# One block for constants and token embedding, in groups of eight tiles

## What was changed

The blocks of constants and embedding become one. Small vectors, bins, w2 and the first quarter of the tokens are loaded first, the large weights and the other tokens after them. Groups have eight tiles instead of four, and the loop is unrolled. The bias of the similarities is added by a matrix product of a row of ones with the repeated bias, into the same PSUM bank; similarities are 64 columns wide instead of 128. The weight transposes stand behind the similarities of group 0, and ScalarE copies them out. VectorE now shifts group g before it weighs group g-1. The set of ScalarE's functions is loaded by name, here and in `double_stats`.

```diff
-def load_constants(nc, w, k):
-def embed_tokens(nc, w, k, H, stats):
+def load_and_embed(nc, w, k, H, stats):
...
+        G = 8
+        simb = m.sb("simb", [1, G, 64])
+        hT = [m.sb(f"hT{u}", [P, G * P]) for u in range(2)]
+        ex = [m.sb(f"ex{u}", [P, G, 64]) for u in range(2)]
+        prob = [m.sb(f"prob{u}", [P, G, 64]) for u in range(2)]
+        psim = [m.ps((P, G, 64)) for u in range(2)]
...
             @block.sync
             def _(sp):
+                sp.dma_start(rawb[:, :], w["L0_tok_bin_embeddings"]).then_inc(s_bin, 16)
+                sp.dma_start(w2[:, :], w["L0_tok_w2"]).then_inc(s_w2, 16)
+                tokens(0)
+                sp.dma_start(til_i[:, :], w["x"].rearrange("b (t c) -> (b t) c", c=P)).then_inc(s_til, 16)
+                sp.wait_ge(s_id, 4)
+                sp.dma_start(k["bins"][0:BINS, 0:P], w["L0_tok_bin_embeddings"]).then_inc(s_bins, 16)
+                sp.dma_start(k["bins"][64:64 + BINS, P:2 * P], w["L0_tok_bin_embeddings"]).then_inc(s_bins, 16)
                 for src, n in loads:
+                    sp.dma_start(raw[0:src.shape[0], j:j + n, :], src).then_inc(s_wts, 16)
                     j += n
+                for c in range(1, 4):
+                    tokens(c)
...
             @block.tensor
             def _(pe):
...
+                def similarity(g):
+                    u = g % 2
+                    if g == 1:
+                        pe.wait_ge(s_keepw, 5)
+                    pe.wait_ge(s_relu, g + 1)
+                    after(pe, s_sub, g - 1)
+                    nc.tensor.matmul(psim[u][:, :, :].rearrange("p a b -> p (a b)"), k["ones"][0:1, :], simb[:, :, :].rearrange("p a b -> p (a b)"),
+                                     start=True, stop=False, skip_group_check=True)
+                    for s in range(G):
+                        ins = nc.tensor.matmul(psim[u][:, s, :], hT[u][:, P * s:P * s + P], simw[:, :], start=False, stop=(s == G - 1), skip_group_check=True)
+                    ins.then_inc(s_sim, 1)
...
+                def turn_weights():
+                    pe.wait_ge(s_wts, 16 * len(loads))
+                    pe.wait_ge(s_wc, 6)
+                    for bank, j, n, dst in turned:
+                        for f in range(n):
+                            ins = T(bank[:, P * f:P * f + P], raw[:, j + f, :], k["ident"][:, :])
+                        ins.then_inc(s_turnw, 1)
+
+                for g in range(NG):
+                    similarity(g)
+                    if g == 0:
+                        turn_weights()
+                    if g >= 1:
+                        turn(g - 1)
+                    if g == 2:
+                        pe.wait_ge(s_bins, 32)
+                    if g >= 2:
+                        embed(g - 2)
+                turn(NG - 1)
+                embed(NG - 2)
+                embed(NG - 1)
...
             @block.scalar
             def _(act):
+                nc.scalar.dma_start(w1[:, :], w["L0_tok_w1"].rearrange("a c -> c a")).then_inc(s_col, 16)
+                nc.scalar.dma_start(b2[:, :], w["L0_tok_b2"].rearrange("(c a) -> c a", a=1)).then_inc(s_col, 16)
...
+                nc.scalar.preload_act_table_set("natural_log_exp_and_others")
...
+                for g in range(NG):
+                    if g + 1 < NG:
+                        relu(g + 1)
+                    exponent(g)
+                    if g == 0:
+                        for j, (bank, _, n, dst) in enumerate(turned):
+                            act.wait_ge(s_turnw, j + 1)
+                            nc.scalar.copy(dst, bank[:, 0:P * n]).then_inc(s_keepw, 1)
+                    if g >= 1:
+                        keep_turned(g - 1)
+                    if g >= 2:
+                        keep(g - 2)
...
             @block.vector
             def _(dve):
...
-                def shift(g, u):
-                    st = Steps(dve, s_dve, g, 2)
+                def shift(g):
+                    u = g % 2
+                    st = Steps(dve, s_dve, g, 1)
                     dve.wait_ge(s_sim, g + 1)
-                    st.link(nc.vector.tensor_tensor(ex[u][:, :, 1:BINS], psim[u][:, :, 1:BINS],
-                                                    simb[:, 1:BINS].unsqueeze(1).broadcast_to([P, 4, BINS - 1]), ALU.add))
-                    st.link(nc.vector.tensor_reduce(mx[u][:, :], ex[u][:, :, 1:BINS], AX.X, ALU.max))
-                    nc.vector.tensor_tensor(ex[u][:, :, 1:BINS], ex[u][:, :, 1:BINS], spread(mx[u][:, :], BINS - 1),
+                    st.link(nc.vector.tensor_reduce(mx[u][:, :], psim[u][:, :, 1:BINS], AX.X, ALU.max))
+                    nc.vector.tensor_tensor(ex[u][:, :, 1:BINS], psim[u][:, :, 1:BINS], spread(mx[u][:, :], BINS - 1),
                                             ALU.subtract).then_inc(s_sub, 1)
...
-                for g, u, first, last, lead in pairs(dve, NG):
-                    if not first:
-                        weigh(g - 1, 1 - u)
-                    shift(g, u)
-                    if not isinstance(g, int) or g >= 4:
-                        take_stats(g - 4)
+                for g in range(NG):
+                    shift(g)
+                    if g >= 1:
+                        weigh(g - 1)
+                    if g >= 3:
+                        take_stats(g - 3)
...
 def double_stats(nc, k, stats, mean, rstd, rstd2):
...
             @block.scalar
             def _(act):
+                nc.scalar.preload_act_table_set("natural_log_exp_and_others")
                 for j, dst in enumerate((rstd, rstd2)):
```

More of the change, by code:

```diff
@@ L147, in _ @@
                 guess_root(nc, act, rstd, var, s_guess, s_act, 0)
-def load_constants(nc, w, k):
+def load_and_embed(nc, w, k, H, stats):
     with ExitStack() as ctx:
[L153 to L168, removed]
+        m = Mem(nc, ctx, "tok", k["banks"])
+        raw = m.sb("raw", [P, 17, P])
+        rawb, rawv = m.sb("rawb", [BINS, P]), m.sb("rawv", [11, P])
+        tok = m.sb("tok", [P, TOK], I32)
+        til_i = m.sb("til_i", [NT, P], I32)
+        til_f = m.sb("til_f", [NT, P])
+        live, dead = m.sb("live", [P, NT]), m.sb("dead", [P, NT])
+        w1, b2 = m.sb("w1", [P, 1]), m.sb("b2", [P, 1])
+        w2, w2T = m.sb("w2", [P, P]), m.sb("w2T", [P, P])
+        simw = m.sb("simw", [P, 64])
+        G = 8
[3 more added lines that the diff above has]
+        prob = [m.sb(f"prob{u}", [P, G, 64]) for u in range(2)]
+        pT = [m.sb(f"pT{u}", [P, HALF]) for u in range(2)]
+        mx, sm, inv = ([m.sb(f"{n}{u}", [P, G]) for u in range(2)] for n in ("mx", "sm", "inv"))
+        psim = [m.ps((P, G, 64)) for u in range(2)]
+        pp = [m.ps() for u in range(2)]
+        b0 = m.used
+        pe_ = [k["banks"][:, b0 + 2 * u:b0 + 2 * u + 2, :] for u in range(2)]
+        s_id, s_vec, s_bin, s_w2, s_til, s_col, s_wts, s_bins = (m.sem(n) for n in ("id", "vec", "bin", "w2", "til", "col", "wts", "bins"))
+        s_tok = [m.sem(f"tok{c}") for c in range(4)]
+        s_f, s_w, s_wc, s_zero, s_turnw, s_keepw = (m.sem(n) for n in ("float", "weights", "wcopied", "zero", "turnw", "keepw"))
+        (s_relu, s_sim, s_sub, s_exp, s_prob, s_pT, s_pTc, s_emb, s_out) = (m.sem(n) for n in (
+            "relu", "sim", "sub", "exp", "prob", "pT", "pTc", "emb", "out"))
+        s_dve, s_dve2 = m.sem("dve"), m.sem("dve2")
+        NG = NT // G
@@ L171, in load_constants @@
         tms = ["L0_attn_tm_q", "L0_attn_tm_k", "L0_attn_tm_v", "L0_attn_tm_g"]
-        nvec = len(vectors) + len(tms)
+        loads = [(w[f"L0_attn_{n}"].unsqueeze(1), 1) for n in ("Wq", "Wk", "Wv", "Wg")]
+        loads += [(w["L0_attn_W1"].rearrange("(f p) c -> p f c", p=P), 4),
+                  (w["L0_attn_W2"].rearrange("p (f c) -> p f c", f=4), 4),
+                  (w["L1_ffn_fc1_w"].rearrange("e o i -> o e i"), 4),
+                  (w["L0_attn_Wo"].unsqueeze(1), 1)]
+        turned = [(k["banks"][:, b0 + j, :], 4 * j, 4, dst) for j, dst in enumerate(
+            (k["W4"][:, :, :].rearrange("p a b -> p (a b)"), k["W1T"][:, :], k["W2T"][:, :, :].rearrange("p a b -> p (a b)"),
+             k["fc1T"][:, :, :].rearrange("p a b -> p (a b)")))]
+        turned.append((psim[1][:, :, :].rearrange("p a b -> p (a b)")[:, 0:P], 16, 1, k["Wo"][:, :]))
         with nc.Block() as block:
@@ L175, in _, with tokens @@
             def _(sp):
+                x = w["x"].rearrange("b (t c) -> (b t) c", t=1).rearrange("(a b) c -> a (b c)", a=1)
+                def tokens(c):
+                    part = slice(TOK // 4 * c, TOK // 4 * c + TOK // 4)
+                    sp.dma_start(tok[:, part], x[:, part].broadcast_to([P, TOK // 4])).then_inc(s_tok[c], 16)
+                sp.dma_start(rawb[:, :], w["L0_tok_bin_embeddings"]).then_inc(s_bin, 16)
[5 more added lines that the diff above has]
+                sp.dma_start(k["bins"][64:64 + BINS, P:2 * P], w["L0_tok_bin_embeddings"]).then_inc(s_bins, 16)
                 j = 0
                 for src, n in loads:
```

(208 more changed lines are left out.)

## The computation

```python
def _L0_tok_ref(expr_tokens, bin_embeddings, w1, b1, w2, b2):
    zero_mask = expr_tokens == 0
    x = expr_tokens.astype(jnp.float32)[..., None]
    h = jax.nn.relu(jnp.matmul(x, w1) + b1)
    enc = jnp.matmul(h, w2) + b2
    bins = bin_embeddings[1:]                       # 50 x 128
    sim = jnp.einsum('cld,nd->cln', enc, bins)
    probs = jax.nn.softmax(sim, axis=-1)
    emb = jnp.einsum('cln,nd->cld', probs, bins)
    return jnp.where(zero_mask[..., None], bin_embeddings[0], emb)
```

## Where the time went without the edit

| | |
|---|---|
| time, median of 3 runs | 1650.28 us (1643.44 to 1654.49) |
| profiled execution, its time | 1652.09 us |
| profiled execution, span of the profile | 1650.3 us |
| granted TensorE clock, mean | 0.845 |
| busy: TensorE, VectorE, ScalarE, GpSimd | 1311.1, 1055.8, 612.8, 448.3 us |
| first instruction of the attention block | 96.3 us |

### Its profile

One profiled execution on the slowest core, in us unless ns is written; L12 is line 12 of the kernel. 1 busy time (PEld: TensorE's weight loads), 2 busy tenths in 40 slices (PEclk: granted clock), 3 DMA queues, 4 the chain that ended last, 5 costly groups with the idle time before them and its releaser, 6 DMA issues. The chain is left out here.

```text
span 1650.3 us, 26246 instructions
## 1 busy us (share of the span) xinstructions
PE 1311.1 (79%) x9481; PEld 1029.9 (62%) x9481; DVE 1055.8 (64%) x2338; ACT 612.8 (37%) x1155; POOL 448.3 (27%) x300
## 2 busy tenths in 40 slices
PE   4637899889889869997499869975839898858886
PEld 3525777767667656772499858854738787744443
DVE  3838678778867843445899966674265767853443
ACT  2554555545445224433599613221110010013432
POOL 0005414525432400000000057888602422400111
PEclk9967898999989869998555559887969999978998
DMA  3000000000000001113100023336360000000101
GB/s 133 0 15 0 2 1 0 0 0 0 0 0 0 0 14 27 35 42 106 10 0 0 0 54 62 51 64 175 29 182 0 1 1 0 0 0 14 32 25 32
DMA packets 59993, 45.84 MB, mean 28 GB/s; under 512 B 13511, under 2 KB 54426, under 8 KB 58906
## 3 DMA queue, kind: packets, MB, share of 16 engines
q1 hardware_dynamic: 48644, 36.33, 7.2%
q0 software_dynamic: 11264, 8.66, 3.9%
q10 hardware_dynamic: 22, 0.01, 0.0%
HBM read 27.94 MB, written 17.04 MB: 27 GB/s over the span
## 5 line engine op out<-in xcount | busy, mean ns | idle before, releaser
L1539 POOL DMA_INDIRECT ex_sel<-rows,moe_lists x64 | 75.9, 1186 | 419.3 <-DVE moe_lists L1574 400.1
L1327 PE MATMUL banks<-moe_W,all_LM 128*128 (+1 forms) x512 | 117.2, 424 | 13.2 <-DVE all_LM L1424 13.2
L2367 PE MATMUL banks<-sc_YF,sc_inv 128*128 128x256 f32 x448 | 104.6, 398 | 23.8 <-POOL sc_YF L2405 23.8
L1327 PEld LDWEIGHTS banks<-moe_W,all_LM 128*128 128x128 f32 x512 | 112.3, 331 | 14.6 <-issue 10.8
L1466 POOL DMA_INDIRECT acc<-moe_y,moe_lists x64 | 108.5, 1695 | 31.6 <-issue 18.6
L2367 PEld LDWEIGHTS banks<-sc_YF,sc_inv 128*128 128x128 f32 x448 | 89.7, 201 | 38.7 <-issue 17.9
L984 DVE TENSOR_TENSOR at_pm<-banks,at_see 128x768 f32<-128x768 f32 x64 | 58.3, 952 | 76.4 <-PE banks L802 76.4
L2395 ACT COPY all_HX<-banks 128x512 f32<-128x512 f32 x32 | 18.8, 586 | 221.2 <-PE banks L2367 150.4
L802 PE MATMUL banks<-at_qc,at_kc 32*128 32x128 f32 x1280 | 80.9, 317 | 9.6 <-ACT at_pm L635 5.0
L802 PEld LDWEIGHTS banks<-at_qc,at_kc 32*128 32x128 f32 x1280 | 65.7, 207 | 31.2 <-DVE at_pm L984 9.0
L635 ACT COPY at_pm<-banks 32x128 f32<-32x128 f32 (+1 forms) x192 | 56.5, 295 | 75.8 <-PE banks L802 74.0
(11 more groups left out here) (512 smaller groups left out, 3233.3 us busy)
## 6 DMA issues: line engine op xcount, KB each, us to landing
tok_tok<-in_x SPq DMA_DIRECT2D x4, 1024.0 KB, 8.0
acc<-all_HX SPq DMA_DIRECT2D x16, 256.0 KB, 2.3
rows<-rl_xn SPq DMA_DIRECT2D x16, 256.0 KB, 2.4
ex_W<-in_L_ffn_W SPq DMA_DIRECT2D x16, 256.0 KB
out<-ff_yo SPq DMA_DIRECT2D x16, 256.0 KB, 2.2
all_LM<-in_c_fwd SPq DMA_DIRECT2D x1, 2816.0 KB, 10.3
sc_inv<-in_c_inv SPq DMA_DIRECT2D x1, 2816.0 KB, 10.0
ex_sel<-rows,moe_lists POOLq DMA_INDIRECT x64
```

The costliest lines, as they stand in the source:

```text
L1327: ins = nc.tensor.matmul(ps[u][:, q, :], R[u][:, P * q:P * q + P], W2[:, i * 4 + u, :, :].rearrange("p a b -> p (a b)"), start=True, stop= ...
L1539: nc.gpsimd.indirect_dma_start(sel[e % 2][:, c, :], None, rows, bass.IndirectOffsetOnAxis(ap=lists[:, e, c:c + 1], axis=0)).then_inc(s_gat ...
L2367: ins = nc.tensor.matmul(pz[j % 4][:, W_ * h:W_ * h + W_], inv[:, at[c, h] + mat, :], YF[:, c, src, :], start=(n == 0), stop=(n == 2 * len ...
```

## A guess before measuring

The prediction took a TensorE-VectorE ring to bound the embedding loop: 17.5 us gained at the start, 14.8 us given back in the block, 2.6 us saved in the statistics, about 5.5 us in sum; 1645 us, range 1631 to 1654 us.

## Measured

Change in run time: +0.54%.

The changed kernel takes 1658.85 us (median of 8 runs, 1655.75 to 1661.97) against 1650.97 us before (median of 8 runs): a ratio of 1.0054 of the means, 95% interval 1.004 to 1.0068. It is about 8 us slower, where 5.5 us of gain were forecast.

A forecast was written before the change was run, and what follows sets the result against it.

The forecast's parts named there:

- a ring: Embedding loop: similarity, shift, weighing of the group before, turn, older embedding, next similarity each wait in turn; 8.8 us a round.
- turn and embedding: TensorE's steps in a loop round of eight tiles: 0.9 us for turns and 2.1 us for embeddings.
- the length of a round: Embedding loop: 8.8 us for eight tiles, against 6.7 us for the same tiles before.
- bias and similarities: TensorE's steps in a loop round of eight tiles: 1.0 us for the bias and 1.7 us for similarities.
- VectorE's steps with hand-overs: In a loop round of eight tiles: 2.9 us for seven VectorE steps and 0.2 us for hand-overs.
- the unlikely case of 1675 us: Embedding loop: TensorE idles each round, gets half its clock, rounds grow 5 us; chance of over 1% slower 0.05.
- the first relu: The embedding's first activation, at 26.07 us before, starts near 8.5 us with loads reordered, a gain of 17.5 us.
- the end of the second similarities: Start of the embedding block: 11 us from the first activation to there, weight transposes among them.
- the round without an embedding: Early loop round that has no embedding yet: 6.7 us.
- five full rounds: Main part of the embedding loop: five rounds of the ring, 44 us.
- the tail: End of the embedding block: 14.5 us for the last two groups.
- the 2.6 us of table loads: Statistics after the embedding block: two exposed table loads of 1.28 us are lost, 2.6 us in all.

## Afterwards

### Why the prediction was right and wrong

The forecast was 1645 us in a range of 1631 to 1654 us; 1658.85 us were measured. That the new order makes a ring was right; the step that failed is the cost of turn and embedding in a round of that ring, priced at TensorE's full clock, and with it went the direction.

Right: that the new order makes a ring of TensorE and VectorE, in which each waits for the other once a round (one pass of the loop, a group of eight tiles). With VectorE's order put back alone, the weighing of the last group ahead of the shift of the next, the kernel took 1632.5 us, the block ended 31.0 us earlier, and a round went from 10.3 to 5.15 us with TensorE busy throughout. This is the main cause of the loss: the change gained 14.6 us at the start and 2.6 us in the statistics, and its order on one engine cost more than both, the 31.0 us of the block.

Wrong: the length of a round, forecast as 8.8 us and measured as 10.3 us. The terms were 3.0 us for turn and embedding (measured 4.4), 2.7 us for bias and similarities (3.1), and 3.1 us for VectorE's steps with hand-overs (2.9). The term that failed is turn and embedding, taken from rows of a TensorE at full clock. In the changed kernel TensorE waits 2.87 us a round, and the clock granted behind the wait is 0.51, the level of 1.2 GHz. With TensorE kept busy through that wait by idle transposes, and nothing else changed, turn and embedding took 2.31 us at a clock of 1.00, a round 8.24 us, and the kernel 1648.76 us. The forecast had named this fall of the clock, but only as the unlikely case of 1675 us, 5 us a round for about all of TensorE's work; it came in every round, mostly for part of that work. The Trainium skill ("TensorE: Matmul & The Clock Gate", section "What's actually happening") says that the slow clock is the state at rest and that activity releases it; these traces agree, with 0.51 behind the wait and 1.00 where the wait was filled.

A second error of the same term hid part of the first. It adds the durations of turn and embedding, but these overlap: before, from the start of a turn (59.02 us) to the next similarities (60.16 us) it is 1.14 us for four tiles, so 2.3 us for eight and not 3.0. At full clock the round would have been shorter than forecast, as the 8.24 us show. That the forecast of a round was off by 1.5 us and not by more is luck.

The sum by steps, forecast against measured: the first relu at 8.5 us, 11.5 us measured (+3.0); from there to the end of the second similarities 11 us, 14.9 us (+3.9); the round without an embedding 6.7 us, 9.6 us (+2.9); five full rounds 44 us, 51.7 us (+7.7); the tail 14.5 us, 13.9 us (-0.6). Together 17 us, and the block ended at 101.6 us instead of 84.5 us. The first of these is a load: the last of eleven small vectors was issued at 5.40 us and TensorE could use it only at 10.95 us, while tokens and weights were loading. In the second, group 0's bias and similarities took 2.07 and 3.67 us after a wait of 6.64 us, group 1's 1.12 and 2.00 us. The same records took the times of group 0 at a clock of 0.50 elsewhere, but the profile shows 1.00 for group 0, so that the clock is the cause there is not shown. In the round without an embedding the excess is the clock's: its turn, bias and similarities ran at 0.50 throughout, bias and similarities again in 2.07 and 3.67 us.

Right: the 2.6 us of table loads. The Trainium skill ("ScalarE: Activation LUTs", section "Table sets: the hidden batching unit") says that one set holds both logarithm and exponential; the trace agrees, with no load between the two after. It also lists tanh in the plain set of the exponential; here too the trace agrees, since after the change, with the set of logarithm and exponential loaded, the first tanh of attention has a load of 1.28 us ahead of it that the kernel before does not have. The forecast missed that load; no effect of it on the time could be seen.

The bias product is a second, smaller part of the loss. Without it the kernel took 1645.88 us, with a round of 8.5 us and the wait still there; with the order put back and the product kept, 1632.5 us. At the end of the block the order put back returned 31.0 us, TensorE kept busy 13.8 us and the product left out 13.4 us; these returns overlap and must not be added.

### What to carry to other kernels

When the order of two steps on one engine is swapped, follow one round over all engines in program order: if each step waits for the one before, the round is the sum of the engines' times and not their maximum. Then ask at which clock TensorE's steps behind a wait will run: the rows before showed turn and embedding at 1.00, and behind the new wait of 2.87 us they ran at 0.51. Work that an earlier loop hid may decide: here the weighing of the last group had to run during the similarities of the next.

### What the runs showed of the hardware that was not expected

In the changed kernel the granted clock fell in every wait of 2.87 us, once a round of about 10 us, and stood at 0.50 to 0.53 behind it. In the kernel before, with a wait of about 1.1 us in each round of 3.3 us, it stayed at 1.00 from 40 to 80 us. With the bias product left out the waits were as long, but the clock was still 1.00 over two of them (49.20 to 52.08 and 66.40 to 69.20 us) and fell only behind them, so the length of a wait alone does not say where the clock falls.

Halving the columns of the similarities from 128 to 64 gave almost nothing: sixteen records, two for each of eight tiles, took 2.00 us at a clock of 1.00, and eight records with 128 columns took 1.05 us before. The weight loads of the same stretches took 1.86 and 1.08 us, about as long as the products themselves; that they set the pace is a reading of these rows, and no run here took them away.
